# Attention between two expert layers: maxima products, copies and normalizations set in another order and on another engine

**Profile.** The page is one execution under the profiler, slowest core; times in us unless marked ns, Lnnn a source line. Parts: engine busy times, 40 slices in busy tenths (PEclk is TensorE's granted clock), DMA queues, the critical chain, the costliest instruction groups (busy, mean ns, idle before and its releaser), DMA issues.

```text
span 1115.9 us, 25861 instructions
## 1 busy us (share of the span) xinstructions
PE 924.4 (83%) x7836; PEld 693.1 (62%) x7836; DVE 789.7 (71%) x3880; ACT 556.5 (50%) x1348; POOL 601.4 (54%) x746
## 2 busy tenths in 40 slices
PE   7736999999936888888988888888884389999996
PEld 7724888888713565555656655555552278888884
DVE  5595666666656788887888888888875855556553
ACT  5432333333312667776777777667663333333332
POOL 4045667666422556664655565656331566666662
PEclk9999999999955999999999999999997589999998
DMA  9074111111084334444343333344300611111110
GB/s 276 1 156 107 43 43 46 45 42 45 26 206 131 96 99 110 116 115 102 101 108 106 100 105 97 95 115 105 99 3 1 158 44 43 40 43 46 43 40 15
DMA packets 77995, 92.40 MB, mean 83 GB/s; under 512 B 9412, under 2 KB 68492, under 8 KB 72616
## 3 DMA queue, kind: packets, MB, share of 16 engines
q1 hardware_dynamic: 69160, 73.62, 25.3%
q0 software_dynamic: 8704, 17.13, 5.5%
HBM read 58.88 MB, written 30.22 MB: 80 GB/s over the span
## 4 chain that ended last, share of the span: by engine, by line
PE 55%; DVE 28%; DMA 6%; ACT 5%; issue 4%; SPq 1%; POOL 0%; POOLq 0%; ACTq 0%; DVEq 0%
DVE bank L1170 14%; PE bank L1393 11%; PE bank L1347 6%; PE bank L1349 6%; PE bank L1348 5%; PE bank L1358 5%; DVE maxs L1170 3%; PE bank L1479 3%; DMA q_stack<-negmaxT 3%; PE bank L1417 3%; DVE k_stack L1051 3%; PE bank L1298 2%; ACT prob L854 2%; PE bank L1442 1%; PE bank L1342 1%
## 5 line engine op out<-in xcount | busy, mean ns | idle before, releaser
L1170 DVE CUSTOM_DVE_ANT_0 bank<-bank,mask_qk 128x256 f32<-128x256 f32 (+1 forms) x1024 | 331.1, 390 | 83.6 <-PE bank L1442 60.7
L655 POOL TENSOR_SCALAR_AFFINE_SELECT prob<-prob 128x512 f32<-128x512 f32 x256 | 158.1, 635 | 201.6 <-ACT prob L854 200.7
L854 ACT ACTIVATE prob<-bank 128x512 f32<-128x512 f32 x384 | 218.4, 601 | 51.5 <-PE bank L1458 48.0
L1136 DVE SCALAR_TENSOR_TENSOR ffn_space<-ffn_space,prob,bank 128x256 f32<-128x256 f32 x272 | 118.6, 478 | 146.0 <-ACT ffn_space L763 143.9
L759 ACT COPY ffn_space<-bank 128x256 f32<-128x256 f32 x272 | 88.0, 376 | 251.6 <-PE bank L1358 251.6
L599 POOL DMA_INDIRECT prob<-token_rows,ids x136 | 140.0, 1029 | 48.0 <-issue 44.3
L1393 PE MATMUL bank<-down_s,ffn_space 128*128 x1088 | 154.0, 285 | 1.3 <-ACT ffn_space L759 1.3
L1393 PEld LDWEIGHTS bank<-down_s,ffn_space 128*128 128x128 f32 x1088 | 132.1, 191 | 24.8 <-issue 23.2
L1170 DVE DVE_READ_ACCUMULATOR2_ANT maxs<- 128x1 f32 x1024 | 144.1, 141 | 0.0
L1458 PE MATMUL bank<-q_stack,k_stack 98*128 98x256 bf16 x512 | 100.4, 279 | 17.0 <-DMA q_stack<-negmaxT 16.7
L1442 PE MATMUL bank<-k_stack,q_stack 96*128 96x256 bf16 x512 | 97.7, 284 | 13.9 <-DMA k_stack<-qk_parts 8.8
(11 more groups left out here) (179 smaller groups left out, 1841.1 us busy)
## 6 DMA issues: line engine op xcount, KB each, us to landing
q_stack<-qk_parts SPq DMA_DIRECT2D x32, 576.0 KB
k_stack<-qk_parts SPq DMA_DIRECT2D x96, 192.0 KB
qk_parts<-ffn_space SPq DMA_DIRECT2D x64, 192.0 KB, 2.3
token_rows<-rows SPq DMA_DIRECT2D x16, 528.0 KB, 8.1
rows<-x SPq DMA_DIRECT2D x8, 520.0 KB, 7.2
rows<-in_x SPq DMA_DIRECT2D x8, 512.0 KB, 7.2
prob<-token_rows,ids POOLq DMA_INDIRECT x136, 2.6
x<-norm_space,ids POOLq DMA_INDIRECT x68, 2.3
```

What stands on the lines that cost most here:

```text
L655: g.affine_select(out=some, in_=some, compare_op=ALU.is_ge, fill=0.0, base=0, pattern=[[0, 4], [1, P]], channel_multiplier=-1).then_inc(pr ...
L854: s_.activation(dst, src[:, :], ACT.Exp).then_inc(st_free, 1)
L1136: ins = v_.scalar_tensor_tensor(hid[:, w, h], silu[:, w, h], slot_rows[:, u, W0 + e:W0 + e + 1], UP[w][:, h], ALU.mult, ALU.mult)
L1170: ins = v_.tensor_tensor_reduce(src[:, j * keys:(j + 1) * keys], src[:, j * keys:(j + 1) * keys], mask_qk[:, 0:keys], 1.0, LEAST, ALU.add, ...
```

**Starting point.**

| | before |
|---|---|
| time, median of 3 runs (lowest to highest) | 1120.02 us (1116.36 to 1120.11) |
| the profiled execution: its time, its span | 1117.72 us, 1115.9 us |
| PE (TensorE) busy | 924.4 us, 83% |
| DVE (VectorE) busy | 789.7 us, 71% |
| ACT (ScalarE) busy | 556.5 us, 50% |
| POOL (GpSimd) busy | 601.4 us, 54% |
| DVE reductions of the maxima (L1170), whole kernel | x1024, 331.1 us |
| the same between 430 and 700 us of the span | x560, 181.2 us |
| from 500 to 600 us: PE, DVE, ACT, POOL busy | 87.01, 83.27, 70.19, 56.64 us |
| from 500 to 600 us: granted clock of PE | 0.98 |

**Task.**

```python
x = x + 0.5 * _L0_ffn_ref(_layernorm(x, axis=-1), macro_w, micro_w, gate_w, up_w, down_w)
x = x + _L0_attn_ref(_layernorm(x, axis=-1), Wq, bq, Wk, bk, Wv, bv, Wo, bo, attn_scale)
x = x + 0.5 * _L0_ffn_ref(_layernorm(x, axis=-1), macro_w, micro_w, gate_w, up_w, down_w)

# attention, 16 heads of 8 channels:
scores = jnp.einsum('bqhd,bkhd->bhqk', q, k) * attn_scale[0]
scores = jnp.where(mask[None, None], -jnp.inf, scores)   # blocks of 64, causal
attn = jax.nn.softmax(scores, axis=-1)
out = jnp.einsum('bhqk,bkhd->bqhd', attn, v).reshape(B, T, C)
return out @ Wo.T + bo
```

**Modification.**

- VectorE takes units 0 and 1 of the next batch's maxima first, then residual, unit 2, statistics, unit 3, aggregation, unit 4, the copy of mean and variance, and unit 5.
- TensorE issues units 0 to 2 of the maxima of batch b + 2 right behind the transposes of the negated maxima of batch b + 1, ahead of the last scores unit. Before, units 0 and 1 stood behind that unit and unit 2 stood in the next iteration behind the value product.
- ScalarE copies the value sums PV behind the first exponential, and v behind the second one. Before, both stood ahead of the first.
- The normalization ahead and the centring of x2 go from ScalarE to GpSimd, as `tensor_scalar` operations. The centring keeps its sign now, so the logits are copied and not negated. `ln1_shift` is not needed any more, and `ln1_tiles` counts tiles normalized by GpSimd, four a pair, from pair 3 on.

```diff
             def split_k_first(n):
                 pool.wait_ge(q_split, n + 1)
                 split_first(kf, k_part, n, 3, use_k(n))
+
+            def norm_ahead(n, some):
+                pool.wait_ge(ln1_scales, 1)
+                pool.wait_ge(a_full, use_xnT(n - 1) + 1)
+                for k in some:
+                    t = 4 * n + k
+                    g.tensor_scalar(xn[:, 0, k, :], tile(rows, t, 0, C), rows[:, t, MEAN:MEAN + 1],
+                                    ln1_rstd[:, t:t + 1], ALU.subtract, ALU.mult).then_inc(ln1_tiles, 1)
+
+            def centre_x2(b):
+                pool.wait_ge(x2_step, X2_STEPS * (b - 1) + 3)
+                if b >= 2:
+                    pool.wait_ge(b_full, use_b(b, 2) + 1)
+                for k in range(2):
+                    g.tensor_scalar(xn2[:, k, :], tile(rows, 2 * (b - 1) + k, 0, C), mv2[:, k, 0:1], None,
+                                    ALU.subtract).then_inc(xn2_done, 1)
 
             def mask_probs(b, g4):
 
...
                         split_rest(k_part, n + 2, 3, k_split)
                     if has["main"]:
                         mask_probs(b, 1)
+                    if has["prev2"]:
+                        centre_x2(b - 1)
                     if has["a"]:
                         split_q_first(n + 2, 64 * (i + 1 + r), 1 - r)
                     if has["main"]:
                         mask_probs(b, 2)
+                    if has["norm"]:
+                        norm_ahead(n + 3, range(0, 2))
                     if has["a"]:
                         split_rest(q_part, n + 2, 0, q_split)
                     if has["main"]:
                         mask_probs(b, 3)
                     if has["a"]:
                         split_k_first(n + 2)
+                    if has["norm"]:
+                        norm_ahead(n + 3, range(2, 4))
 
                 attention_loop(pool, iteration)
 
...
                     wait(act, nm_in[1], 32 * n)
                 s_.copy(negmaxT[:, :], BA[0:2 * HEADS, 0:P].bitcast(BF16)).then_inc(a_free, 1)
 
-            def norm_ahead(n):
-                act.wait_ge(ln1_scales, 1)
-                act.wait_ge(a_full, use_xnT(n - 1) + 1)
-                for k in range(4):
-                    t = 4 * n + k
-                    ins = s_.activation(xn[:, 0, k, :], tile(rows, t, 0, C), ACT.Identity,
-                                        bias=ln1_shift[:, bass.ds(t, 1)], scale=ln1_rstd[:, bass.ds(t, 1)])
-                ins.then_inc(ln1_done, 1)
-
-            def centre_x2(b):
-                act.wait_ge(x2_step, X2_STEPS * (b - 1) + 3)
-                if b >= 2:
-                    act.wait_ge(b_full, use_b(b, 2) + 1)
-                for k in range(2):
-                    ins = s_.activation(xn2[:, k, :], tile(rows, 2 * (b - 1) + k, 0, C), ACT.Identity,
-                                        bias=mv2[:, k, 0:1], scale=-1.0)
-                ins.then_inc(xn2_done, 1)
-
             def round_up():
                 act.wait_ge(w_up, 16)
                 s_.copy(up_hi[:, :], up_raw).then_inc(weights_hi, 1)
...
 
                 def iteration(i, v):
                     b, n, u, r, has = stages(i, v)
+                    if has["main"]:
+                        exps(b, 0, (0,))
                     if has["prev"]:
                         act.wait_ge(pv_done, 4 * b)
                         s_.copy(pv_s[:, :, :], PV[:, :].rearrange("p (a q) -> p a q", a=2)).then_inc(pv_out, 1)
+                    if has["main"]:
+                        exps(b, 0, (1,))
                     if has["v"]:
                         evac_v(n)
                     if has["main"]:
-                        exps(b, 0)
+                        exps(b, 0, (2,))
                     if has["a"]:
                         evac_xnT(n + 2, r)
                     if has["main"]:
                         exps(b, 1)
                     if has["a"]:
                         evac_q(n + 2)
-                    if has["prev2"]:
-                        centre_x2(b - 1)
                     if has["main"]:
                         exps(b, 2, (0,))
                     if has["prev"]:
...
                         exps(b, 3, (0,))
                     if has["prev2"]:
                         act.wait_ge(b_full, use_b(b, 3) + 1)
-                        s_.mul(tiles(logits, 2 * (b - 2), 2).rearrange("p t c -> p (t c)"),
-                               BB[:, 0:2 * NLOG], -1.0).then_inc(b_free, 1)
+                        s_.copy(tiles(logits, 2 * (b - 2), 2).rearrange("p t c -> p (t c)"),
+                                BB[:, 0:2 * NLOG]).then_inc(b_free, 1)
                     if has["main"]:
                         exps(b, 3, (1,))
                         if has["nxt"]:
                             evac_negmax(n if u == 0 else n + 1, 1 - u)
                         exps(b, 3, (2,))
-                    if has["norm"]:
-                        norm_ahead(n + 3)
 
                 attention_loop(act, iteration)
 
...
                     b, n, u, r, has = stages(i, v)
                     ahead = has["main"] and has["nxt"]
 
-                    for unit, x2 in enumerate((lambda: residual(b - 1, n - 1 + u, 1 - u), lambda: x2_stats(b - 1),
-                                               lambda: x2_aggr(b - 1), lambda: x2_keep(b - 1))):
-                        if ahead:
-                            maxima(b + 1, (unit,))
-                        if has["prev2"]:
-                            x2()
                     if ahead:
-                        maxima(b + 1, range(4, 6))
+                        maxima(b + 1, range(0, 2))
+                    if has["prev2"]:
+                        residual(b - 1, n - 1 + u, 1 - u)
+                    if ahead:
+                        maxima(b + 1, (2,))
+                    if has["prev2"]:
+                        x2_stats(b - 1)
+                    if ahead:
+                        maxima(b + 1, (3,))
+                    if has["prev2"]:
+                        x2_aggr(b - 1)
+                    if ahead:
+                        maxima(b + 1, (4,))
+                    if has["prev2"]:
+                        x2_keep(b - 1)
+                    if ahead:
+                        maxima(b + 1, (5,))
                     if has["prev"]:
                         divide(b)
                     if ahead:
...
                     unit_max(0, unit // 3, unit % 3, 0, 0)
                 negmax_transposes(0, 0)
                 pe.wait_ge(stack_in[0][1], 64)
-                for unit in range(2):
+                for unit in range(3):
                     unit_max(1, 0, unit, 0, 1)
 
                 def iteration(i, v):
...
                         weigh_values(b - 1, 3, 1 - u)
                     if has["v"]:
                         project_v(n, r)
-                    maxima_ahead((2,))
                     if has["main"]:
                         pe.wait_ge(nm_in[u], 32 * (n + 1))
                     for g in range(4):
...
                                 router2(b)
                             if g == 3 and k == 1 and ahead:
                                 negmax_transposes(n if u == 0 else n + 1, 1 - u)
+                            if g == 3 and k == 1 and b + 2 < BATCH:
+                                pe.wait_ge(stack_in[1 - r][u], 64 * (i + 1 + r))
+                                for unit in range(3):
+                                    unit_max(b + 2, 0, unit, 1 - r, u)
                         if g == 0:
                             if has["a"]:
                                 xn_transposes(n + 2)
...
                             if has["a"]:
                                 project(wk_s, use_k(n + 2), r)
                         if g == 3:
-                            if not known(b) or b + 2 < BATCH:
-
-                                pe.wait_ge(stack_in[1 - r][u], 64 * (i + 1 + r))
-                                for unit in range(2):
-                                    unit_max(b + 2, 0, unit, 1 - r, u)
                             if has["prev"]:
                                 project_out(b)
                             if has["main"]:
...
```

More of the change, by code:

```diff
@@ L127, in macaron @@
         ln1_rstd = sb("ln1_rstd", [P, NT])
-        ln1_shift = sb("ln1_shift", [P, NT])
         norm_space = sb("norm_space", [P, 2 * 1024])
@@ L221, in macaron @@
         ln1_scales = sem("ln1_scales")
+        ln1_tiles = sem("ln1_tiles")
         bo_added = sem("bo_added")
@@ L623, in add_bias @@
             def add_bias(n):
-                pool.wait_ge(ln1_done, n + 1)
+                if n < 3:
+                    pool.wait_ge(ln1_done, n + 1)
+                else:
+                    pool.wait_ge(ln1_tiles, 4 * (n - 2))
                 g.tensor_tensor(tiles(rows, 4 * n, 4)[:, :, 0:C], tiles(rows, 4 * n, 4)[:, :, 0:C],
@@ L1214, in x2_aggr @@
                 wait_apart(dve, x2_step, X2_STEPS * (b - 1) + 2)
-                wait(dve, xn2_done, b - 1)
+                wait(dve, xn2_done, 2 * (b - 1))
```

(10 more changed lines are left out.)

**Forecast.** It took VectorE as most loaded, TensorE close behind, and the succession of batches as setting the end. Gains of 0.3 and 0.7 us made 1.0 us a pair, 16 us for 16 pairs: 1104 us, range 1085 to 1124.

**After the run.** The edit hardly moved the run time (+0.46%).

The kernel after takes 1123.8 us (median of 6 runs, 1122.8 to 1124.42), the kernel before 1116.49 us in the runs beside it (median of 6, 1115.7 to 1120.11). The ratio is 1.0046, with a 95% interval from 1.0027 to 1.0065: slower by about half a per cent. The forecast was 1104 us and faster. One of the 10 runs of the kernel with the old order of units took 1497.6 us at a granted clock of 0.58, against 0.94 to 0.95 in its others, and its ratio leaves that run out.

What follows compares the result with a forecast made beforehand.

Steps and rivals of the forecast that it cites:

- The step that failed: Value sums copied between exponentials on ScalarE: a score bank is released earlier but the transposes behind are delayed, put at zero.
- the two terms that were booked as gains: Issuing units 0 to 2 together, 0.3 us at an even border; centring moved to Pool, 0.7 us at an odd one.
- The load and the waits: Attention loop: VectorE carries most load, TensorE close behind; VectorE's waits for maxima products, 2.35 us a batch, can be won.
- The units of maxima: Even border: units 0 to 2 issued together shrink VectorE's waits, but later last scores give nearly all back; 0.3 us gain.
- The centring: Odd border, where the chain runs through ScalarE: the 0.68 us centring goes to Pool, which has room; 0.7 us gain.
- The normalization: ScalarE, every second batch: its 1.64 us stood behind the last exponential, where ScalarE waited anyway.
- The other side: Later last exponential and v between exponentials hold up TensorE 1 us per even border beyond odd gains; about 1128 us.

**Why the prediction was wrong.**

**The main cause.** The kernel became slower because ScalarE copies v, and the value sums, between the first exponentials and no longer ahead of them. v's product lies in the bank that the next transposes of the normalized rows write, so TensorE waits 1.11 us for the v copy once in each pair of batches, in the iteration that carries the projections. It is called the even iteration here and measured from one copy of the negated maxima on ScalarE to the next. With these copies alone put back the even iteration fell from 17.35 to 16.46 us, and the kernel from 1123.8 to 1113.71 us, below the kernel before (ratio 0.9963, interval 0.9946 to 0.9981). With the units of maxima in their old order the same step was worth 0.77 us an even iteration and 5 us of the kernel. Both copies went back together, so that it is v's copy which costs the time rests on the wait in the trace.

**The step that failed.** The prediction put the copies at zero: a score bank released earlier against later transposes behind. It did not follow the bank to its next user in TensorE's program. The copies cost 0.77 us an even iteration with the old order of units and 0.89 us with the new one. Added up over the even iterations of the profiles that is 8.5 and 10.6 us, and by the ratios of the whole times 5 and 9 us. What the sooner released score bank gives back is within these numbers, and it did not cover the cost.

This term alone doesn't explain the miss. With the copies put back ahead of the exponentials the kernel was 0.4% faster than before, about 4 us, and not the 16 us forecast. So the two terms that were booked as gains, 0.3 and 0.7 us a pair, were too large as well.

**The load and the waits.** The prediction called VectorE the most loaded engine, with TensorE close behind, and priced the idle time of VectorE. Between 500 and 600 us of the kernel before TensorE was the busier one, 87.01 against 83.27 us. Nor did VectorE's waits for maxima products (41.2 us before, in 270 us) follow the time: they fell to 38.6 us in the slower kernel after, and were 44.8 us in the kernel with the copies put back, which is faster than both.

**The units of maxima.** The prediction saw that the last scores unit would stand about 1 us later on TensorE and delay exponential, mask and value sums ahead of v, and it still booked 0.3 us of gain. v did start 0.60 us later behind the negated maxima's copy (3.14 against 2.54 us). In the rest of the iteration a part came back, and the net was a loss of 0.23 us an even iteration with the copies ahead and 0.35 us with them between. In the whole time no loss can be told with the copies ahead: the ratios are 0.9968 with the old order and 0.9963 with the new one. VectorE's wait for unit 2, 12.8 us in 270 us, went away, and its waits for the other units rose by 10.2 us: it waits for unit 3 instead, which comes behind the scores. The mechanism was named rightly, but the term of 0.3 us of gain was in truth a loss or nothing.

**The centring.** It was forecast to leave the chain at the odd border and save 0.7 us a pair. It saved 0.57 us (0.59 us with the other parts in place), and not at a border but inside the even iteration: the time from the start of the q projection to that of the k projection went from 4.79 to 4.22 us. With the moves to Pool alone the kernel took 1114.71 us, ratio 0.9968 with an interval from 0.9953 to 0.9983. The whole-kernel gain was 4 us, and not the 11 us of 16 times 0.7 us: the even iterations of the profile gained 7.5 us in all, and the odd ones became 2.1 us longer. TensorE's waits for the negated maxima's DMA rose from 6.0 to 11.4 us in the stretch from 430 to 700 us. By the median it took 2.4 us from issue to landing, and 1.9 us before. The prediction had no term for this, and why the DMA lands later is open.

**The normalization.** It was said to stand where ScalarE waited anyway, and so to be worth nothing by its removal. With the normalization and the centring both moved, and nothing else changed, v starts 2.55 us behind the negated maxima's copy (2.54 before) and the transposes 5.53 us, the same as before. ScalarE's wait ahead of the value sums' copy grew from 17.1 to 31.1 us between 430 and 700 us, about the 14.7 us that the normalization took there. So the trace agrees with the prediction, though the normalization was not moved by itself.

**The other side.** The strongest way to be slower was named: a later last exponential and v between exponentials, 1 us at each even border beyond what the odd ones give back, 1128 us in the end. The even iteration grew by 0.55 us net, since the centring paid for a part, and the kernel took 1123.8 us. It was this way that came true, at about half its size; slower by over 0.5% had been given a chance of 0.14. Its price was not worked out: 1 us net at each of 16 borders would add 16 us to the 1120 us before, and not 8 us. And if v between exponentials could hold TensorE by 1 us, the sum needed a reason to put the copies at zero; it gave none with a number.

**Pool's operations as the rival cause.** With both operations put back on ScalarE, and the rest of the change left in, the kernel took 1129.63 us. So their 0.60 and 0.79 us on Pool, against 0.39 and 0.48 us on ScalarE, are not what made it slower; together these moves saved 0.59 us an even iteration. "Perfetto Trace Analysis" of the Trainium skill says under "Optimizing Scalar/DVE Operations" that VectorE and GpSimd share a read port of SBUF, so that moving work between those two may not help. Here the work came from ScalarE, and the runs show a gain of 0.57 us an even iteration.

**What to carry to other kernels.**

When an evacuation of a bank is moved later, look up who writes that bank next and when it wants to: a copy of 0.8 us that hides on an engine with idle time can hold a busier one. An operation issued earlier on a busy in-order engine pushes back all behind it, so ask whether the pushed one starts a chain over other engines. And test a bundle of reorderings part by part by the length of one iteration: here a gain of 0.57 us, a loss of 0.23 us and a loss of 0.89 us were each plain in the trace, while the whole time moved by half a per cent. But run the whole time too: the odd iterations took back part of what the even ones gained, so an iteration's gain times the number of pairs promises too much.

**What was not expected of the hardware.**

VectorE's copy of mean and variance into the rows, 128x4 elements, took 609 ns on average after and 404 ns before; with the units' old order and the rest of the change it took 163 ns, and with the operations back on ScalarE 607 ns. So neither its size nor Pool's new operations set it. What differs is where the copy falls beside Pool's masks of 128x512. In all 18 copies between 430 and 700 us of the kernel after it begins 0.04 to 0.06 us behind a mask and ends with it:

```profile
575.11 0.64 POOL L674 TENSOR_SCALAR_AFFINE_SELECT prob<-prob 128x512 f32<-128x512 f32 x1 [2.47 <-ACT prob L861]
...
575.16 0.61 DVE L1231 COPY rows<-mv 128x4 f32<-128x4 f32 x1
...
575.68 0.28 DVE L1177 CUSTOM_DVE_ANT_0 bank<-bank,mask_qk 128x128 f32<-128x128 f32 x1
```

The mask runs to 575.75 us and the copy, begun 0.05 us behind it, to 575.77 us. With the units in their old order and the rest changed, all 18 copies begin while no operation on Pool is under way, and each takes 0.16 or 0.17 us:

```profile
572.41 0.16 DVE L1231 COPY rows<-mv 128x4 f32<-128x4 f32 x1
...
572.57 0.63 POOL L674 TENSOR_SCALAR_AFFINE_SELECT prob<-prob 128x512 f32<-128x512 f32 x1 [2.77 <-ACT prob L861]
```

The mean of the kernel before mixes the two: 6 copies of 0.17 us with no mask begun before them, 9 of 0.5 us begun 0.16 or 0.17 us behind a mask, and 3 of 0.6 us begun 0.06 us behind one. "SBUF — State Buffer" of the Trainium skill says in "SBUF: two separate sides" that VectorE in a 2-port mode and GpSimd take a shared pair of ports as an exclusive lock for a whole instruction. The trace agrees with that, though no run here took the port alone. What the longer copy costs was not separated from the units' order. It is not nothing: in an odd iteration of the kernel after, the chain that ended last goes through it (0.47 us from 591.61 us on).
